# Regrouping the streamed routing of the first attention: picks, places, slots and weights in one group, scatters one half group earlier

### What does this kernel compute?

```python
x = x + jnp.tanh(g_xattn[0]) * _L0_xattn_ref(ctx_1024, _layernorm(x, axis=-1), ...)
x = x + jnp.tanh(g_ffn[0]) * _L0_ffn_ref(_layernorm(x, axis=-1), L0_ffn_Wg, L0_ffn_bg, ...)
...
def _L0_ffn_ref(x, Wg, bg, W1, b1, W2, b2):
    gate_probs = jax.nn.softmax(x @ Wg + bg, axis=-1)
    _, top_idx = jax.lax.top_k(gate_probs, 2)
    expert_mask = jax.nn.one_hot(top_idx, gate_probs.shape[-1], dtype=gate_probs.dtype).sum(-2)
    selected = gate_probs * expert_mask
    selected = selected / (selected.sum(-1, keepdims=True) + 1e-08)
    ...
```

### What was edited?

A round's picks are in units 0, 1 and 2 of the group with `v` 0 (before: 0, 2 and 5). Its places are in unit 4 (before: 7), its slots in unit 5 (before: unit 0 of the next group), and its weights in units 6 and 7 (before: units 2 and 3 of the next group). The 16 scatters are in the 16 units of the groups with `v` 1 and 2 (before: from unit 4 of `v` 1 to unit 3 of `v` 3). The number of instructions of every kind is the same; the waits of TensorE move with them.

```diff
@@ -1048,8 +1048,6 @@
                         pe.wait_ge(routing.xT_ready, 2 * before + 1)
                     if v == 0:
                         pe.wait_ge(routing.step_done, routing.at(before, "pick", 1))
-                    if v == 1:
-                        pe.wait_ge(routing.step_done, routing.at(before, "place", 1))
                 if u == 0 and exists(g + 1, NG):
                     pe.wait_ge(normed_ready, g + 2)
                     if exists(g - 3, NG):
@@ -1070,21 +1068,25 @@
                     pe.wait_ge(proj_ready, g - 1)
                     if v == 3 and routed:
                         pe.wait_ge(routing.xT_ready, 2 * h + 2)
+                    if v == 0 and routed:
+                        pe.wait_ge(routing.step_done, routing.at(h, "place", 1))
                     for t in range(2):
                         last = nc.tensor.transpose(p_turn[:, t, :], projT[:, t * P:(t + 1) * P], ident[:])
                     last.then_inc(proj_turned, 1)
-                if routed and u == 7 and v != 1:
+                if routed and u == 7 and v in (2, 3):
                     pe.wait_ge(stream_ready, streams_done(g))
                     if v == 2:
                         routing.turn(pe, h, 0)
                     if v == 3:
                         routing.logits(pe, h)
-                    if v == 0:
-                        routing.places(pe, h)
-                if routed and u == 4 and v == 3:
+                if routed and u == 4 and v in (3, 0):
                     if exists(g + 1, NG):
                         pe.wait_ge(rows_lo_ready, g + 2)
-                    routing.turn(pe, h, 1)
+                    if v == 3:
+                        routing.turn(pe, h, 1)
+                    if v == 0:
+                        pe.wait_ge(stream_ready, streams_done(g - 1))
+                        routing.places(pe, h)
                 ga, ua = unit_before(g, u, 3)
                 ja = j if u >= 3 else 1 - j
                 if exists(ga, NG):
@@ -1256,14 +1258,14 @@
                         routing.normalise(vec, h, v - 2)
                     if (v, u) == (3, 7):
                         routing.take_logits(vec, h)
-                    if v == 0 and u in (0, 2, 5):
-                        routing.pick(vec, h, (0, 2, 5).index(u))
-                    if (v, u) == (0, 7):
+                    if v == 0 and u in (0, 1, 2):
+                        routing.pick(vec, h, u)
+                    if (v, u) == (0, 4):
                         routing.take_places(vec, h)
-                    if (v, u) == (1, 0):
+                    if (v, u) == (0, 5):
                         routing.find_slots(vec, h)
-                    if v == 1 and u in (2, 3):
-                        routing.weigh(vec, h, u - 2)
+                    if v == 0 and u in (6, 7):
+                        routing.weigh(vec, h, u - 6)
 
         routing.begin_on_vector(vec)
         over_groups(vec, steps)
@@ -1278,7 +1280,7 @@
             h = round_of(v, m)
             routed = exists(h, routing.ROUNDS)
             for u in range(UN):
-                sending, n = (h, u - 4) if v == 1 and u >= 4 else (m - 2, u + 4) if v == 2 else (m - 2, u + 12) if v == 3 and u < 4 else (-1, 0)
+                sending, n = (h, u) if v == 1 else (m - 2, u + UN) if v == 2 else (-1, 0)
                 if exists(sending, routing.ROUNDS) and n == 0:
                     routing.payload_complete(pool, sending)
                 gs, us = unit_before(g, u, 1)
```

### What does the profiler show before the change?

One profiled execution on the slowest core, in us unless ns is written; L12 is line 12 of the kernel. 1 busy time (PEld: TensorE's weight loads), 2 busy tenths in 40 slices (PEclk: granted clock), 3 DMA queues, 4 the chain that ended last, 5 costly groups with the idle time before them and its releaser, 6 DMA issues. The chain is left out here.

```text
span 2151.3 us, 46881 instructions
## 1 busy us (share of the span) xinstructions
PE 1846.9 (86%) x14121; PEld 1701.4 (79%) x14121; DVE 1445.0 (67%) x3714; ACT 1511.0 (70%) x4578; POOL 1151.8 (54%) x1426
## 2 busy tenths in 40 slices
PE   4999999999999999997179999099999998549990
PEld 3899999999999999996179999067777776449990
DVE  4688888887777777776334444658777777537762
ACT  2788888888888888885068887077767775337770
POOL 3443446555463635454635556533466666547774
PEclk7899999999999999999589999589999999669995
DMA  4996000000000000000188775600000000148878
GB/s 116 308 313 176 2 2 15 8 10 12 8 15 4 19 2 17 5 14 14 35 267 286 227 228 156 156 1 1 7 19 21 21 20 21 38 143 252 252 227 235
DMA packets 135950, 197.48 MB, mean 92 GB/s; under 512 B 17375, under 2 KB 102774, under 8 KB 131521
## 3 DMA queue, kind: packets, MB, share of 16 engines
q1 hardware_dynamic: 105472, 153.24, 25.0%
q0 software_dynamic: 17664, 33.88, 4.6%
q10 hardware_dynamic: 12608, 7.87, 1.2%
HBM read 119.68 MB, written 81.28 MB: 93 GB/s over the span
## 5 line engine op out<-in xcount | busy, mean ns | idle before, releaser
L1290 POOL TENSOR_TENSOR a_probs<-a_exps,a_rsums 128x512 f32<-128x512 f32 x256 | 266.5, 1041 | 367.5 <-DVE a_rsums L1176 324.5
L1149 ACT ACTIVATE a_exps<-a_p_scores,a_negmax 128x128 f32<-128x128 f32 x1024 | 364.9, 378 | 6.4 <-DVE a_negmax L1180 6.3
L488 POOL DMA_INDIRECT rows_dram<-a_r_payload,a_r_slots x256 | 257.2, 1005 | 81.1 <-issue 55.2
L1034 PE MATMUL a_p_scores<-a_kvT,a_queries 128*128 128x128 f32 x2048 | 270.9, 275 | 0.0
L1034 PEld LDWEIGHTS a_p_scores<-a_kvT,a_queries 128*128 128x128 f32 x2048 | 252.1, 192 | 0.0
L2160 POOL TENSOR_TENSOR a_key_heads<-a_keys,a_head_mask 128x512 f32<-128x512 f32 x128 | 133.1, 1040 | 181.9 <-PE a_p_scores L1968 169.4
L1185 DVE TENSOR_TENSOR a_probsT_lo<-a_p_probsT,a_probsT_hi 128x512 fp32r<-128x512 f32 x256 | 176.6, 690 | 67.1 <-ACT a_probsT_hi L1134 64.8
L1149 ACT ACTIVATION_READ_ACCUMULATOR a_exps<-a_p_scores,a_negmax 128x1 f32 x1024 | 221.3, 216 | 0.0
L1735 POOL DMA_INDIRECT pairs_dram<-m0x_result,m0x_targets x142 | 143.2, 1009 | 132.1 <-ACT m0x_result L1678 57.2
L1192 DVE TENSOR_TENSOR a_attended_lo<-a_p_attended,a_attended_hi 128x512 fp32r<-128x512 f32 x256 | 176.5, 690 | 53.9 <-ACT a_attended_hi L1141 53.2
L1141 ACT CAST a_attended_hi<-a_p_attended 128x512 fp32r<-128x512 f32 x256 | 151.2, 591 | 82.7 <-PE a_p_attended L993 71.9
(11 more groups left out here) (339 smaller groups left out, 5721.7 us busy)
## 6 DMA issues: line engine op xcount, KB each, us to landing
m0x_weights<-m_weights_dram SPq DMA_DIRECT2D x71, 514.0 KB
rows_dram<-a_r_payload SPq DMA_DIRECT2D x32, 1040.0 KB, 26.8
m1x_weights<-m_weights_dram SPq DMA_DIRECT2D x71, 384.0 KB
m0x_rows<-rows_dram SPq DMA_DIRECT2D x71, 130.0 KB
m1x_rows<-rows_dram SPq DMA_DIRECT2D x71, 130.0 KB
m0c_pairs<-pairs_dram SPq DMA_DIRECT2D x32, 256.0 KB
m1c_pairs<-pairs_dram SPq DMA_DIRECT2D x32, 256.0 KB, 6.1
x_sb<-in_x_dram SPq DMA_DIRECT2D x8, 512.0 KB
```

The lines of the kernel that those rows point to most:

```text
L488: pool.indirect_dma_start(out=self.rows_dram, out_offset=bass.IndirectOffsetOnAxis(ap=self.slots(h)[:, t, k:k + 1], axis=0), in_=self.payl ...
L1034: last = nc.tensor.matmul(p_scores[u % 2][:, i, :], queries[:, 4 * half + i, b, :, :], kvT[j][:, b, :, :], start=True, stop=True)
L1149: last = nc.scalar.activation(exps[u % 2][:, i, :], p_scores[u % 2][:, i, :], ACT.Exp, bias=negmax[u % 2][:, i:i + 1], accum_out=sums[u % ...
L1290: nc.gpsimd.tensor_tensor(probs[us % 2][:], exps[us % 2][:], rsums[us % 2][:].unsqueeze(2).broadcast_to([P, 4, P]), ALU.mult).then_inc(pro ...
```

### How long did it take before?

| | before |
|---|---|
| median of 3 executions | 2151.99 us (2150.23 to 2153.39) |
| the profiled execution's own time, and its span | 2153.06 us, 2151.3 us |
| TensorE (PE) matmul busy | 1846.9 us (86%) |
| VectorE (DVE) busy | 1445.0 us (67%) |
| ScalarE (ACT) busy | 1511.0 us (70%) |
| GpSimd (POOL) busy | 1151.8 us (54%) |
| mean granted TensorE clock | 0.928 of full speed |

### What was predicted before the run?

TensorE was taken to bound the attention (busy 846.76 of 850 us), with one chain behind it. 5.2 - 1.5 = 3.7 us later, plus about 0.5 us in the attention, gave 2156.2 us, range 2152.0 to 2160.0 us.

### What happened to the run time?

The edit hardly moved the run time (+0.27%).

The changed kernel takes 2157.34 us (median of 20 executions, 2152.25 to 2160.34), the kernel before 2150.69 us (median of 20, 2146.94 to 2156.68). The ratio is 1.0027, 95% interval 1.0020 to 1.0034: by the ratio 5.8 us slower, 4.3 to 7.3.

The account below looks back on a forecast made before the run.

Parts of the forecast that it names:

- the main mechanism: Behind the attention, fourteen scatters instead of ten come ahead of round 7's layer norm factor: 4 x 1.3 = 5.2 us later.
- within 0.2%: Whole kernel: the forecast outcome that the time changes by no more than 0.2%, given chance 0.5.
- slower by over 0.2%: Whole kernel: the forecast outcome that the change costs more than 0.2%, given chance 0.44.
- Round 6's weights earlier by 1.5 us: Behind the attention: places no longer wait for TensorE's last projections, so these weights are ready earlier, put at 1.5 us.
- The strongest way to the other side: Attention's end: idle places bring round 6's weights some 5 us earlier, cancelling the four scatters; about 2151.5 us.
- The loss inside the attention: Packing a round's VectorE steps into one group may hold TensorE up: 0 to 2 us, about 0.5 in the sum.
- Round 7's own chain has the same steps in the same order: Behind the attention: round 7's chain keeps its steps and order; no term for it in the sum.

### Why was the prediction right, and which terms were off?

The prediction said 2156.2 us, within 2152.0 to 2160.0 us, slower; measured were 2157.34 us against 2150.69 us, 1.0027 times as long (1.0020 to 1.0034). The direction and the main mechanism were right. The single number is nearer than the forecast of the difference was: 4.2 us were forecast and 5.8 us measured, and the kernel before took 2150.69 us in the 20 executions, not the 2151.99 us that the sum started from. The prediction gave "within 0.2%" the larger chance (0.5) and "slower by over 0.2%" the smaller (0.44); the measured ratio is in the latter, with the lower end of its interval on the border.

**The main cause: GpSimd's program order behind the attention.** Round 7's layer norm factor is made by twelve small GpSimd steps that stand in the same list as round 6's scatters. Because the scatters now begin four units earlier in the program, fourteen of them come ahead of that factor instead of ten, while behind the attention no earlier idle time exists that they could use: they start when round 6's weights are ready, whatever their unit. The prediction had four scatters at 1.3 us, 5.2 us. The trace shows 17.64 us from round 6's weights to the factor before and 22.74 us after, 5.10 us more. With only the scatters put back into their old units it was 17.60 us and the kernel took 2151.70 us against 2152.34 us before. With only four scatters moved ahead of the factor in the old kernel it was 22.78 us and the kernel took 1.0016 times as long (1.0006 to 1.0027). With the factor moved ahead of six scatters in the changed kernel, it was 14.12 us and the time came to 0.9990 of before (0.9979 to 1.0001).

**Round 6's weights earlier by 1.5 us: right in size, only in part for the reason given.** From the reading of its logits to its weights it took 12.70 us instead of 14.23 us. The reason given was that the places no longer wait for TensorE's last projections. They do come sooner behind the mask of the picks: read 1.24 us after it instead of 2.01 us. But the way from the places to the weights grew by as much, from 2.70 to 3.42 us, because VectorE now has steps of the attention's last rows in between. What is left is the mask itself, there 8.04 us after the logits instead of 9.52 us, because the picks are packed. With the later picks one unit back, and places, slots and weights where the change has them, the mask took 9.51 us and only 0.29 us of the gain was left. So the size of this term was partly luck. The strongest way to the other side, weights 5 us earlier that cancel the scatters, did not come about: the mask is there only at 1010.72 us, 0.8 us later by the clock than before, since the attention itself ends later. (By the prediction's own terms that way gives 5.2 - 5 + 0.5 = 0.7 us, so about 2152.7 us and not 2151.5.)

**The loss inside the attention, put at 0 to 2 us and 0.5 us in the sum: too small.** From a mark ahead of the first routing step that moved to the reading of round 6's logits it is 2.37 us. Of it 1.0 us arises in group 8 and 0.8 us in group 12, and about 0.1 us in each of the later rounds. In groups 8 and 12 VectorE also takes the row statistics; it was busy 26.21 of the 29.10 us of group 8 already before (third column of busy times):

```profile
290.90:320.00 29.10, 29.10 (x238) 28.05 (x237) 26.21 (x74) 25.31 (x92) 13.42 (x23) 1.00 0.01 2
```

The prediction looked at TensorE's and VectorE's busy share over 850 us, where VectorE has 20% to spare, and not at the groups in which it has 10%. In group 8 of the changed kernel TensorE waits 0.2 us for probabilities whose softmax reciprocal on VectorE came late, behind the second part of the picks. The reciprocal before the change, then after it:

```profile
299.06 0.16 DVE L1176 RECIPROCAL a_rsums<-a_sums 128x4 f32<-128x4 f32 x1
```

```profile
300.87 0.18 DVE L1178 RECIPROCAL a_rsums<-a_sums 128x4 f32<-128x4 f32 x1
```

Then it waits 0.2 us for VectorE's rows and 0.3 us for the reading of the places, which used to be needed three units later; 0.5 us more, the longest wait, stands just ahead of the transposes that need that reading, with no cause named by the trace. The kernel before has no such waits there. That the packing is the cause, and not the scatters, is shown by the run with all scatters in their old units, which loses 2.27 us there. Moving the later picks one unit back does not help: that run loses 2.72 us, and TensorE in group 8 then waits 0.9 us for VectorE's rows and 0.7 us for the mask. The wait for the mask is of the run's own making, so the run doesn't show that the picks in unit 1 cost nothing. Which share belongs to the steps that come sooner and which to TensorE's earlier places was not separated.

**"Round 7's own chain has the same steps in the same order": right in the steps, wrong in their time.** From factor to weights it takes 15.55 us instead of 16.42 us. Some VectorE steps of the picks took 0.52 to 0.54 us while GpSimd filled the payload at the same time, and 0.22 us with GpSimd idle. Since the factor now comes later but the fills wait for the last scatter as before, GpSimd is through with its fills (at 1047.56 us) when most of the picks begin. The kernel before with only the four scatters moved shows the same: 0.92 us less.

The sum by the traces is 2.37 - 1.53 + 5.10 - 0.87 = 5.07 us, where the prediction had 0.5 - 1.5 + 5.2 = 4.2 us. The term inside the attention was 1.9 us too small, and a gain of 0.9 us that the prediction did not have took back half of that.

### What carries over to other kernels?

Where a pipeline drains, each engine goes through its list as fast as it can, and "earlier by four units" no longer means earlier in time. It means ahead of whatever else stands in that list. Before moving work up, look at the last round and count what now comes ahead of the next step of the chain. And read the room that an engine has from the fullest stretch that the moved steps touch, not from its share over the whole stage.

### What did the runs show of the hardware?

Some of VectorE's small steps with two inputs in SBUF took more than twice as long while GpSimd filled the payload. VectorE's timeline of the kernel before, while GpSimd's fills ran from 1041.75 to 1047.02 us:

```profile
1042.51 0.54 DVE L294 SCALAR_TENSOR_TENSOR a_r_work<-a_r_chosen,a_r_shifted 128x64 f32<-128x64 f32 x1
1043.09 0.22 DVE L295 TENSOR_REDUCE a_r_shifted<-a_r_work 128x8 f32<-128x64 f32 x1
...
1043.66 0.54 DVE L281 SCALAR_TENSOR_TENSOR a_r_work<-a_r_work,r_order 128x64 f32<-128x64 f32 x1
1044.23 0.22 DVE L283 TENSOR_REDUCE a_r_leads<-a_r_work 128x8 f32<-128x64 f32 x1
```

The same lines of the changed kernel, with GpSimd idle:

```profile
1048.45 0.22 DVE L294 SCALAR_TENSOR_TENSOR a_r_work<-a_r_chosen,a_r_shifted 128x64 f32<-128x64 f32 x1
1048.71 0.22 DVE L295 TENSOR_REDUCE a_r_shifted<-a_r_work 128x8 f32<-128x64 f32 x1
...
1049.23 0.22 DVE L281 SCALAR_TENSOR_TENSOR a_r_work<-a_r_work,r_order 128x64 f32<-128x64 f32 x1
1049.48 0.22 DVE L283 TENSOR_REDUCE a_r_leads<-a_r_work 128x8 f32<-128x64 f32 x1
```

The steps with two inputs (lines 294 and 281) go from 0.54 to 0.22 us; the reductions, with one input, take 0.22 us in both. Not every step with two inputs was hit: during the same fills the difference of line 296 took 0.28 us instead of 0.22, and the product of line 310 took 0.29 us in both kernels. The Trainium skill, "GPSIMD Engine Reference", section "Specifications", says that GpSimd's SBUF interfaces are shared with VectorE and contend with VectorE instructions that have two SBUF inputs or run in a 2-port mode; the traces agree on the first for some of these steps (lines 294 and 281) and not for all (line 310), and no run here isolates the second.

A scatter of 128 rows of 520 bytes costs GpSimd 1.3 us of its list, from one to the next, even where it has nothing else to do: 0.98 us of its own and 0.30 us to the next. Round 7's sixteen took 22.5 us from the start of the first to the start of the last, in both kernels; in it is one gap of 3.1 us behind the first, which no run here explains. So in this tail they are the longest thing.

It stays open why the profiled execution of the changed kernel was 5.6 us shorter behind the last scatter. The first mixture is level (261 us from its first transpose to its last result in both), and most of the difference lies in the second attention, whose first to last use of the reciprocals takes 425.2 us instead of 428.9 us, although the granted clock was at 1.2 GHz, the lower of its two levels, for 13.7 us of it in both. It has no part in the result, which rests on the times of 20 executions.
